# Gated cross-attention and routed FFN: fp32 scores in 4 by 2 array tiles, and P as the moving operand

## The diff under test

q and k are projected whole, in one fp32 matmul each, and stay fp32 (`qT`, `kT`); fp16 copies (`q16`, `km16`) serve the guard scores only. `scores` handles a pair of sequences at once: for each of the four head groups (32 rows of the array) and each sequence (64 columns) one fp32 matmul of 256 columns, into one PSUM bank for each head group, and then one matmul with `pick` for each tile. There is one exponential, in fp32, in two halves of 512 columns. `products` loads V of two heads and both sequences as 32 columns of weights and moves P past it; the same with `ones` for the row sums, four matmuls side by side in the columns of the array. The result comes out transposed, with values for both heads of a pair in each row; ScalarE and VectorE keep those that belong to the row (`pick_first`, `pick_second`), and the transpose of the attention output falls away. The bias of v goes into the output bias. Maxima all read one bank, `bank_y`. The last group has no order of its own. Removed lines are left out below, as they stand in the kernel above.

```diff
+        qT = sb("qT", [P, TOK])
+        kT = sb("kT", [P, 2, TOK])
+        qm = sb("qm", [P, 2, HG, TOK])
+        q16 = sb("q16", [P, TOK], F16)
+        km16 = sb("km16", [P, HG, TOK], F16)
+        vb = sb("vb", [P, 2, NP, HP, 2, 2 * D])
+        mx = sb("mx", [P, HG, P], BF16)
+        mT = sb("mT", [P, HG, P], BF16)
+        pf = sb("pf", [P, 2, GH, HG * S])
+        part = sb("part", [P, 2, 2, S])
+        picked = sb("picked", [P, 2, 2, 2, S])
+        linv = sb("linv", [P, 2, 2, S])
 ...
+        s_ps = ctx.enter_context(nc.psum_tensor("s_ps", [P, GH, 512], F32))
         o_ps = ctx.enter_context(nc.psum_tensor("o_ps", [P, 512], F32))
 ...
+            def q_bias(i):
+                act.wait_ge(q_done, i.n + 1)
+                act.wait_ge(q16_ready, i.n)
+                act.activation(qT[:, :], bank_y[:, :], ACT.Identity, bias=bqc).then_inc(qT_ready, 1)
+
+            def k_bias(i):
+                act.wait_ge(k_done, i.n + 1)
+                act.activation(kT[:, i.parity, :], bank_z[:, :], ACT.Identity, bias=bkc).then_inc(kT_ready, 1)
+
+            def v_spread(i):
+                act.wait_ge(v_done, i.n + 1)
                 for b in range(2):
                     rows = slice(64 * b, 64 * b + 64)
+                    last = act.activation(vb[rows, i.parity, :, :, b, :],
+                                          bank_x[rows, :].rearrange("k (p h d) -> k p h d", p=NP, d=2 * D), ACT.Copy)
+                last.then_inc(vb_ready, 1)
 
             def copy_mT(i):
                 act.wait_ge(mT_done, i.n + 1)
+                act.activation(mT[:, :, :].rearrange("r j q -> r (j q)"), bank_y[:, 0:HG * P // 2].bitcast(BF16),
+                               ACT.Copy).then_inc(mT_copied, 1)
+
+            def exps(i, p, full):
+                act.wait_ge(s_done, NP * i.n + p + 1)
+                if full or p >= 2:
+                    act.wait_ge(pv_done, NP * i.n + p - 1)
+                for half in range(2):
+                    act.activation(pf[:, p % 2, 2 * half:2 * half + 2, :], s_ps[:, 2 * half:2 * half + 2, 0:HG * S],
+                                   ACT.Exp, scale=SCALE).then_inc(pf_ready, 1)
+
+            def pick_first(i, p):
+                act.wait_ge(pv_done, NP * i.n + p + 1)
+                act.activation(part[:, :, :, :], heads_ps[:, :, :, 0, :], ACT.Copy, scale=halfm[:, 0:1]) \
+                    .then_inc(part_ready, 1)
 
 ...
+            def q_by_head(i, reused):
+                dve.wait_ge(qT_ready, i.n + 1)
+                if reused:
+                    dve.wait_ge(s_done, NP * (i.n - 1))
+                for j in range(HG):
+                    last = dve.tensor_scalar(qm[:, i.parity, j, :], qT[:, :], headm[:, j:j + 1], None, ALU.mult)
+                last.then_inc(qm_ready, 1)
+
+            def q_half(i):
+                dve.wait_ge(g_done, NGU * i.n)
+                dve.tensor_copy(q16[:, :], qT[:, :]).then_inc(q16_ready, 1)
+
+            def k_by_head(i):
+                dve.wait_ge(kT_ready, i.n + 1)
+                dve.wait_ge(g_done, NGU * i.n)
+                for j in range(HG):
+                    last = dve.tensor_scalar(km16[:, j, :], kT[:, i.parity, :], headm[:, j:j + 1], None, ALU.mult)
+                last.then_inc(km_ready, 1)
+
+            def maxima(i, n):
+                g, m = n // 2, n % 2
+                if n == 0:
                     dve.wait_ge(mT_done, i.n)
+                dve.wait_ge(g_done, NGU * i.n + n + 1)
+                dve.tensor_reduce(mx[:, :, 32 * g + 2 * m:32 * g + 2 * m + 2].rearrange("q j p -> q p j"),
+                                  bank_y[:, :].rearrange("q (p j k) -> q p j k", p=2, j=HG),
+                                  AX_X, ALU.max, negate=True).then_inc(g_max, 1)
+
+            def pick_second(i, p, full):
+                if full or p >= 2:
+                    dve.wait_ge(o_ready, NP * i.n + p - 1)
+                dve.wait_ge(part_ready, NP * i.n + p + 1)
+                dve.scalar_tensor_tensor(out=picked[:, p % 2], in0=heads_ps[:, :, :, 1, :], scalar=halfm[:, 1:2],
+                                         in1=part[:, :, :, :], op0=ALU.mult, op1=ALU.add).then_inc(picked_ready, 1)
 
             def invert_sums(i, p):
+                dve.wait_ge(picked_ready, NP * i.n + p + 1)
+                dve.reciprocal(linv[:, p % 2], picked[:, p % 2, 1]).then_inc(linv_ready, 1)
 
             def normalise(i, p):
                 if p == 0:
+                    dve.wait_ge(y_done, i.n)
                 dve.wait_ge(linv_ready, NP * i.n + p + 1)
+                dve.tensor_tensor(oT[:, p], picked[:, p % 2, 0], linv[:, p % 2], ALU.mult).then_inc(o_ready, 1)
 
 ...
+            def body(i, ahead, behind, ahead2, reused=True, attend=True):
+                if behind:
+                    residual(i.prev())
+                    ln2_all(i.prev())
+                if ahead:
+                    q_by_head(i.next(), reused)
+                    q_half(i.next())
+                if attend:
+                    pick_second(i, 0, behind)
+                    invert_sums(i, 0)
+                    normalise(i, 0)
+                if ahead:
+                    k_by_head(i.next())
                 if ahead2:
                     ln1_stats(i.next().next())
                     ln1_sums(i.next().next())
+                if attend:
+                    pick_second(i, 1, behind)
                 if ahead2:
                     ln1_parts(i.next().next())
+                if attend:
+                    invert_sums(i, 1)
                 if ahead2:
                     ln1_variance(i.next().next())
+                if attend:
+                    normalise(i, 1)
+                    pick_second(i, 2, behind)
+                    invert_sums(i, 2)
+                    normalise(i, 2)
+                if behind:
+                    gate_logits(i.prev())
+                if ahead:
+                    maxima(i.next(), 0)
+                if behind:
+                    best_logit(i.prev())
+                    is_best(i.prev())
+                    by_rank(i.prev())
+                    first_best(i.prev())
+                    one_hot(i.prev())
+                    chosen_lora(i.prev())
+                    lora_high(i.prev())
+                    lora_low(i.prev())
+                if ahead:
+                    maxima(i.next(), 1)
+                if attend:
+                    pick_second(i, 3, behind)
+                    invert_sums(i, 3)
+                if ahead:
+                    maxima(i.next(), 2)
+                if attend:
+                    normalise(i, 3)
+                if ahead:
+                    maxima(i.next(), 3)
                     maxima(i.next(), 4)
                     maxima(i.next(), 5)
                     maxima(i.next(), 6)
                     maxima(i.next(), 7)
                 if behind:
                     finish(i.prev())
 
 ...
+            def project_q(i):
+                pe.wait_ge(xnT_copied, i.n + 1)
+                pe.matmul(bank_y[:, :], wq[:, :], xnT[:, :], start=True, stop=True).then_inc(q_done, 1)
+
+            def project_k(i):
+                pe.wait_ge(cT_copied, i.n + 1)
+                pe.matmul(bank_z[:, :], wkv[:, 0:C], cT[:, :], start=True, stop=True).then_inc(k_done, 1)
+
+            def project_v(i, x_free=None):
+                pe.wait_ge(cT_copied, i.n + 1)
+                if x_free is not None:
+                    pe.wait_ge(x1_ready, x_free)
+                for p in range(NP):
+                    last = pe.matmul(bank_x[:, p * P:(p + 1) * P], cT[:, p * P:(p + 1) * P],
+                                     wkv[:, C:2 * C], start=True, stop=True)
+                last.then_inc(v_done, 1)
+
+            def guard_scores(i, n):
+                g, m = n // 2, n % 2
+                rows = slice(32 * g, 32 * g + 32)
+                if n == 0:
+                    pe.wait_ge(q16_ready, i.n + 1)
+                    pe.wait_ge(km_ready, i.n + 1)
+                else:
+                    pe.wait_ge(g_max, NGU * i.n + n)
+                for h in range(2):
                     for b in range(2):
+                        cols = batch_cols(2 * m + h, b)
+                        last = pe.matmul(bank_y[64 * b:64 * b + 64, h * 256:(h + 1) * 256], q16[rows, cols],
+                                         km16[rows, :, cols], start=True, stop=True)
+                last.then_inc(g_done, 1)
+
+            def guard_transpose(i):
+                pe.wait_ge(g_max, NGU * i.n + NGU)
+                for j in range(HG):
+                    last = pe.transpose(bank_y[:, j * P // 2:(j + 1) * P // 2].bitcast(BF16), mx[:, j, :], identb[:, :])
+                last.then_inc(mT_done, 1)
+
+            def scores(i, p, full):
+                if p == 0:
+                    pe.wait_ge(mT_copied, i.n + 1)
+                    pe.wait_ge(qm_ready, i.n + 1)
+                if full or p >= 1:
+                    pe.wait_ge(pf_ready, 2 * (NP * i.n + p))
```

(146 more changed lines are left out.)

728 lines of the change are left out of this document (156 added, 572 removed).

## The program it belongs to

```python
def xattn(query, context):
    q = (query @ Wq + bq).reshape(B, Tq, H, D)
    kv = (context @ Wkv + bkv).reshape(B, Tk, 2, H, D)
    k, v = kv[:, :, 0], kv[:, :, 1]
    attn = jax.nn.softmax(jnp.einsum('bqhd,bkhd->bhqk', q, k) * D ** (-0.5), axis=-1)
    return jnp.einsum('bhqk,bkhd->bqhd', attn, v).reshape(B, Tq, C) @ Wo + bo

def ffn(x):   # E = 8 experts of rank 4, F = 512
    top1 = jnp.argmax(softmax(x @ gate_W.T + gate_b), axis=-1)
    base = x @ wi_W.T + wi_b
    # of the expert i = top1 of each token:
    return relu(base + (x @ lora_A[i].T) @ lora_B[i].T) @ wo_W.T + wo_b

x = x + tanh(g_xattn) * xattn(layernorm(x), ctx)
x = x + tanh(g_ffn) * ffn(layernorm(x))
```

## The kernel as it stood

| what | value |
|---|---|
| time, median of 3 runs | 579.54 us (576.19 to 581.37) |
| span of the profiled execution | 577.3 us |
| TensorE matmul busy | 500.6 us (87%), 5666 matmul instructions |
| TensorE weight load busy | 381.0 us (66%) |
| VectorE busy | 469.2 us (81%), 1258 instructions |
| ScalarE busy | 386.0 us (67%), 779 instructions |
| GpSimd busy | 94.2 us (16%) |
| DMA | 15.03 MB, mean 26 GB/s |

### One profiled run, no edit

How to read it: one execution, slowest core, us unless ns; L and a number is a source line. 1 busy time by engine, 2 the same in 40 slices (tenths; PEclk the granted TensorE clock), 3 DMA queues, 4 the chain that set the end, 5 groups by cost and what they waited for, 6 DMA issues and landing times.

```text
span 577.3 us, 15324 instructions
## 1 busy us (share of the span) xinstructions
PE 500.6 (87%) x5666; PEld 381.0 (66%) x5666; DVE 469.2 (81%) x1258; ACT 386.0 (67%) x779; POOL 94.2 (16%) x111
## 2 busy tenths in 40 slices
PE   3577789898998987999898989789898998989976
PEld 2455567676776765668676767567676776767653
DVE  6869698998889887698989889498998988798721
ACT  3666476868667675766768686376868766675722
POOL 7110110202020210202002020020202020110110
PEclk9798789999899989889998999789999998999989
DMA  7110000102010100101010010100101000000000
GB/s 155 30 57 1 19 20 28 31 2 57 2 48 9 39 19 23 40 2 37 22 37 19 3 55 3 41 20 21 37 2 56 3 20 2 20 1 20 2 18 19
DMA packets 34068, 15.03 MB, mean 26 GB/s; under 512 B 7956, under 2 KB 33856, under 8 KB 33984
## 3 DMA queue, kind: packets, MB, share of 16 engines
q1 hardware_dynamic: 31728, 13.61, 8.8%
q10 hardware_dynamic: 2256, 0.33, 0.4%
HBM read 9.74 MB, written 4.19 MB: 24 GB/s over the span
## 4 chain that ended last, share of the span: by engine, by line
PE 50%; DVE 19%; ACT 14%; issue 12%; POOL 3%; DMA 1%; ACTq 0%; DVEq 0%; POOLq 0%; SPq 0%
PE bank_e L1163 9%; ACT kh L482 7%; PE bank_d L1117 6%; PE o_ps L1101 5%; PE bank_d L1143 4%; PE st_ps L1082 4%; DVE kl L733 4%; ACT x2n L441 3%; PE bank_b L1062 3%; PE bank_c L1143 2%; POOL rstd L369 2%; PE bank_c L1132 2%; PE bank_a L1062 2%; DVE st L647 2%; PE st_ps L1085 2%
## 5 line engine op out<-in xcount | busy, mean ns | idle before, releaser
L508 ACT ACTIVATE ph<-st_ps 128x512 f16<-128x512 f32 x128 | 76.7, 600 | 74.6 <-PE st_ps L1085 74.6
L369 POOL TENSOR_TENSOR rstd<-var,half_power 128x4 f32<-128x4 f32 x32 | 38.2, 1193 | 444.9 <-DVE var L664 444.9
L761 DVE TENSOR_TENSOR pl<-pf,ph 128x512 f16<-128x512 f32 x128 | 86.7, 687 | 2.3 <-ACT pf L509 1.9
L509 ACT ACTIVATE pf<-st_ps 128x512 f32<-128x512 f32 x128 | 77.3, 604 | 0.0
L1082 PE MATMUL st_ps<-qm,kh 128*128 128x256 f16 x256 | 74.2, 290 | 0.3
L1085 PE MATMUL st_ps<-mT,pick 128*128 128x128 bf16 x512 | 74.0, 228 | 0.0
L1082 PE MATMUL st_ps<-qm,kl 128*128 128x256 f16 x256 | 73.9, 289 | 0.0
L1101 PE MATMUL o_ps<-vh,ph 128*128 128x34 f16 x512 | 58.4, 179 | 4.2 <-DVE pl L761 3.3
L1163 PE MATMUL bank_e<-wot,hid 128*128 128x128 f32 x512 | 60.7, 277 | 0.8 <-ACT hid L531 0.8
L1101 PEld LDWEIGHTS o_ps<-vh,ph 128*128 128x128 f16 x512 | 49.2, 96 | 16.8 <-issue 10.8
L1163 PEld LDWEIGHTS bank_e<-wot,hid 128*128 128x128 f32 x512 | 58.4, 192 | 1.9 <-ACT hid L531 1.5
(11 more groups left out here) (134 smaller groups left out, 1227.4 us busy)
## 6 DMA issues: line engine op xcount, KB each, us to landing
xt<-in_x SPq DMA_DIRECT2D x16, 256.0 KB, 2.9
ct<-in_ctx SPq DMA_DIRECT2D x16, 256.0 KB, 3.7
out<-ot SPq DMA_DIRECT2D x16, 256.0 KB, 2.5
wirows<-in_L_ffn_wi_W SPq DMA_DIRECT2D x1, 256.0 KB
worows<-in_L_ffn_wo_W SPq DMA_DIRECT2D x1, 256.0 KB
wq<-in_L_xattn_Wq ACTq DMA_DIRECT2D x2, 64.0 KB
wk<-in_L_xattn_Wkv ACTq DMA_DIRECT2D x2, 64.0 KB
perm<-in_wo_rows SPq DMA_DIRECT2D x1, 128.0 KB
```

The lines of the kernel that those rows point to most:

```text
L369: pool.tensor_tensor(to[:, :], var[:, :], half_power[:, :], ALU.pow).then_inc(done, 1)
L508: act.activation(ph[:, u % RING, :], st_ps[u % 2][:, :], ACT.Exp, scale=SCALE).then_inc(ph_ready, 1)
L509: act.activation(pf[:, u % RING, :], st_ps[u % 2][:, :], ACT.Exp, scale=SCALE).then_inc(pf_ready, 1)
L761: dve.tensor_tensor(pl[:, u % RING, :], pf[:, u % RING, :], ph[:, u % RING, :], ALU.subtract) \
```

## Measured

Change in run time: +11.7%.

The kernel with the change takes 646.81 us (median of 4 runs, 643.69 to 650.43), beside 579.74 us for the kernel before. The ratio is 1.117, with a 95% interval of 1.112 to 1.123: slower by 12%. The forecast was 502 us.

What follows compares the result with a forecast made beforehand. TensorE and VectorE were both taken to bound the period; their work of 24 and about 23 us wouldn't be reached, so 28.5 us a group: sixteen are 456, with 46 for start and end about 502 us, 80% between 462 and 548.

Steps and rivals of the forecast that it cites:

- four row tiles and two column tiles run at once: Score matmuls on TensorE: if the four row tiles run together, eight score tiles with guards take about 0.7 us, 2.8 a group.
- The way named as the strongest to a slower kernel: Score row tiles on TensorE don't run together: period 35 us or more, time about 605 us; slower had chance 0.07.
- VectorE's work falls from 29 to about 23 us a group: VectorE loses the low half of P (5.4 us) and the q, k, v splits (about 7.7), gains smaller work: 29.3 to about 23.
- wider reciprocals: Reciprocals on VectorE, named with k by head and the picking as work gained within about 23 us a group; no separate size.
- TensorE's work falls from 28 to 24 us: TensorE per group: scores 2.8 us, products 3.5, q and k 1.8 from 3.7, o transposes gone; some 28 to 24.
- the allowance for waits and clock: Per group: neither TensorE's 24 us nor VectorE's 23 is reached, for waits and lower clock; a period of 28.5 us is taken.
- alternation on one bank: Maxima (0.69 us each) share one bank with guard scores, so matmul, maximum and semaphores alternate eight times; no separate cost.
- scores behind exponentials: Scores on TensorE wait for both exponentials of the last pair; no separate cost given.
- a clock that falls with idleness: A TensorE that idles more is granted its lower clock more often; no separate cost given.

## Looking back

### Why the prediction was wrong

The change made the kernel 12% slower (646.8 us for 579.7), where 502 us and 13% faster were forecast. The main cause: TensorE stands in order behind results of VectorE and ScalarE for 6.5 us a group, where it was 2.7, and behind such waits it is granted half its clock for a while, which costs 4.5 us a group where it was 1.3. Against these 7.0 us stands 2.7 us of work saved. Two runs show it by doing more or less of something else. With 43 useless matmuls a group laid into the waits the kernel took 606.7 us, 40 less, at a granted clock of 0.99 in the middle of the run. With VectorE's reciprocals left out, and TensorE's work as it was, it took 589.5 us, 57 less. The two costs are not independent: with the clock held the period fell by 2.5 us and not by 4.1, as VectorE's chain then sets the first part of a group.

- That four row tiles and two column tiles run at once was right: eight fp32 score tiles of 256 columns took 0.48 us, and 0.73 with the small matmuls that add the negated maxima, for an expected 0.7. Products took 1.0 us a pair for 0.9. The way named as the strongest to a slower kernel, row tiles one after the other, did not happen; the slower kernel came by another way.
- That VectorE's work falls from 29 to about 23 us a group was right in sum: 383 us over sixteen groups are 23.9. ScalarE came to 17.5 us for 19. These sums did not show that VectorE's work now lies in a chain ahead of what TensorE needs next. A reciprocal of 128 by 128 values takes 0.95 us, where one of 16 values a partition took 0.25; it was counted only among "wider reciprocals", with no row for it.
- That TensorE's work falls from 28 to 24 us was too low. The balance of period, waits and clock has 29.2 us before and 26.5 after: the start was 1.2 higher, the saving 1.3 smaller. The guard scores, the matmuls of which VectorE takes the maxima, had no term in the sum, though they went from the whole array into 32 by 64 tiles. One such unit with a quarter of the down projection costs 1.42 us, where the same columns on the whole array cost 1.18. With the guard scores on the whole array the kernel took 609.5 us, 37 less, of which a part is the clock. With the waits filled in both kernels the tiles of the guards cost 14.8 us, about 0.9 a group.
- The step that failed is the allowance for waits and clock: a period of 28.5 us over work of 24 left 4.5 us for both. They were 11.0. With the 2.5 us of work this is the whole miss of 9.0 us a group, or 144 us in sixteen. All three reasons that were named (alternation on one bank, scores behind exponentials, a clock that falls with idleness) got one allowance together and no price for any of them; the largest wait was not among them. It is that of the products for picks, which queue on VectorE behind the masks of q and k, a reciprocal and statistics: 52.9 us of the run. TensorE's waits for exponentials were 1.6 us.
- The alternation of guard scores and maxima on one bank, which was expected to cost, cost little as the kernel stands: TensorE waited 12.1 us for maxima in the whole run. With the waits filled it was 29.0 us, so in part it stands hidden behind the other losses.
- The costs don't add. Filled waits and whole-array guards together took 591.9 us, not 570. From the output projection to the transposes of the LoRA factors a group then takes 21.1 to 21.4 us, with either edit or both, and 20.0 without the reciprocals: VectorE's chain sets it. In the kernel before it took 20.1 to 22.1 us, so the change saved nothing there.
- Moving the picks ahead on VectorE gave 632.4 us and a wider reordering 637.4 (four runs between 626 and 642): the waits for picks went, waits for maxima and exponentials came. So it is not one bad place in one queue. Which order would let the changed kernel beat the old one was not found.

### What to carry to other kernels

When a change takes work from every engine and none is left near full, as here with 79, 59 and 43% busy, the new period can be that of a chain through several in-order queues: follow one group through them, with a duration for every operation between two uses of TensorE, before summing busy time. Waits of TensorE have to be priced with what follows them at half clock, here 4.5 us a group beside 6.5 of waits, of which holding the clock gave back 2.5; it can be cheaper to let TensorE compute something useless. Small tiles paid here where many of them stood together; interleaved one by one with whole-array matmuls they cost 0.24 us each time.

### What was not expected of the hardware

- The fall of the clock doesn't follow from the length of one wait. Behind a wait of 2.03 us at the same place TensorE ran at 0.50 for 6 us and more in some groups, and at 1.00 in others of the kernel with whole-array guards. On average it moved with small changes of the kernel: 0.88 in the middle of the changed one, 0.96 without VectorE's reciprocals, 0.94 with the whole-array guards, 0.99 with the waits filled. What decides it in a single group stays open.
- The masks of q, four fp32 operations of 128 by 512 on VectorE, took 3.70 us together, though the median of one is 0.50 us and the longest 1.59. GpSimd's two additions ran just then (with `qm`, `xb` and `x1b` as what each writes). From the timeline of the changed kernel:

```profile
334.87 3.70 DVE L638 TENSOR_SCALAR qm<-qT,masks 128x512 f32<-128x512 f32 x4 [1.28 <-ACT qT L451]
334.97 1.52 POOL L378 TENSOR_TENSOR xb<-xt,bos 128x512 f32<-128x512 f32 x1
...
336.44 1.45 POOL L385 TENSOR_TENSOR x1b<-x,wobs 128x512 f32<-128x512 f32 x1
...
338.83 0.47 DVE L665 SCALAR_TENSOR_TENSOR picked<-o_ps,halfm,part 128x256 f32<-128x256 f32 x1
```

The pick that TensorE waits for stands behind them. The page "SBUF — State Buffer" of the Trainium skill, section "Who interferes with whom", says that the two engines share a pair of ports under an exclusive lock; a mask lengthened by 1.1 us beside an addition of 1.5 us agrees with that. No run took the additions away, so the cause of the long masks was not shown.
